# Shifted-window attention and channel mixing on one core: another order of the groups in the first stage's strip pipeline

## The chip, the cores and the metric

One core of one Trainium2 chip. The metric is device time in microseconds of the whole kernel, one launch, as a median of runs. Engines: TensorE (PE in the profile, its weight loads PEld), VectorE (DVE), ScalarE (ACT), GpSimd (POOL) and SyncE (SP), which issues nearly all DMAs.

## The reference

All in fp32. The input x is 16 images of 96 channels by 56x56. Layer 0 is a Swin block, layer 1 a channel mixing by cosine-normalised queries and keys.

```python
# layer 0, windows of 7x7, image rolled by 3, 12 heads of 8
xn   = layernorm(tokens(x)) * w + b
win  = windows(roll(xn, -3))                       # 49 tokens each
q, k, v = split(win @ qkv_w.T + qkv_b); q = q * 8**-0.5
attn = softmax(q @ k.T + rel_pos_bias + shift_mask)
xres = x + roll(unwindow((attn @ v) @ proj_w.T + proj_b), 3)
h    = gelu(layernorm(xres) @ fc1_w.T + fc1_b) @ fc2_w.T + fc2_b
X    = xres + h
# layer 1, per image
Xn   = (X - mean) * rsqrt(var + 1e-5) * gamma + beta
Q, K, V = w_in @ Xn
A    = sum over pixels of cos(K) * V
out  = w_out @ (A * cos(Q)) + b_out + X
```

## The kernel before, in words

The first stage does layer 0 and writes its result to a scratch tensor in HBM (y). The second stage reads it back image by image and does layer 1; the change doesn't touch it.

The first stage works on strips: one strip is 7 rows of one image, 56 columns, so 8 windows of 49 tokens, 392 tokens. There are 16 x 8 = 128 strips. All engines run the same software pipeline, `halves` (L192): half g, for g from 0 to 131, does one phase of each of five strips. Halves come in pairs, with e = g % 2 for the parity; 8 are unrolled at the head, 6 at the end, and a loop of two halves does the rest. `live(g - n, STRIPS)` says whether strip g - n exists. Within a half the order of each engine's work is written out by hand, in its own `half`, and engines meet at semaphores alone. In half g:

- strip g: SyncE has loaded it (xl, rolled) in the half before; TensorE transposes it to tokens (`to_tokens`, L819), VectorE takes LayerNorm statistics and centres it (`ln_stats`, L472), GpSimd multiplies by the root (`inv_root`, `normalised`), TensorE transposes it back (`to_channels`, L827), ScalarE copies it to window order (`to_windows`, xh), and TensorE makes the keys (`project(wk, ...)`, L832), which ScalarE spreads by head in three copies (`spread_keys`, L720);
- strip g-1: the query product (`project(wq, ...)`), V (`values`, L836, 32 small matmuls), and the scores of two halves of the windows (`attend(0)`, `attend(1)`, L857, 32 small matmuls each); VectorE adds the bias (`biased_scores`, L487) and takes row maxima (L498), GpSimd subtracts them (`shift`, L365), ScalarE takes the exponential (`exponentials`, L686);
- strip g-2: TensorE transposes the probabilities (`transposed_probs`, L869, four times 6), ScalarE copies them (`transposed`, L690), TensorE multiplies by V (`weighted_values`, L878, 96 small matmuls, twice), VectorE divides by the sums (`normed_outputs`), TensorE transposes the output (`to_output_channels`);
- strip g-3: the out projection (`out_project`, L853), VectorE's residual x2 = projection + xr (`residual`, L534), where xr is the same strip of x, loaded a second time by SyncE; then the second LayerNorm's transposes and statistics;
- strip g-4: the second LayerNorm's root and product on GpSimd, transposes to channels, three fc1 blocks (`mlp_up`, L844) with gelu on ScalarE, fc2 (`mlp_down`, six matmuls), the MLP residual (`mlp_residual`, L541, the last item of VectorE's half), and SyncE's store to y (`store_strip`, L278).

The buffers xl, xr, x2 and xo hold two strips, one for each parity. PSUM is 8 banks: 0 to 3 hold scores and then transposed probabilities, 4 to 7 are shared by everything else, so a group that writes one of these waits for the reader of the last use. `BV`, `BX`, `BT_` (L142) are the banks of the weighted values and of the output's transposes.

SyncE's queue has one order too. In half g it waits for `ln1_tok` and loads xl of strip g+1, then loads xr, then stores strip g-4; the store begins with

```python
sp.wait_ge(mlp_out, t + 1)       # in store_strip(t, e), L284
```

and `mlp_out` is counted by `mlp_residual` of that strip. An even strip (e = 0) takes two DMAs for each load or store (53 and 3 columns, as the image is rolled), an odd one four, since its rows may wrap around too. The residual waits for all pieces of its strip:

```python
dve.wait_ge(xr_loaded[e], (t // 2 + 1) * (64 if e else 32))   # in residual(bank, t, e), L536
```

TensorE's half before, in order: output transposes 1, xl to tokens, four groups of probability transposes of which the first two here, query product, V, out projection, xt2 to channels, scores 0, weighted values 0, x2 to tokens, fc1 block 1, probability transposes (two groups), fc1 block 0, output transposes 0, fc1 block 2, xt1 to channels, scores 1, weighted values 1, key product, fc2.

Of the kernel before, what the change touches and what calls it, by code (L numbers as in the profile page):

```python
# [23 lines left out]
STRIPS = B * NW  # L24
# [27 lines left out]
def build(nc, x, wqkv_t, bqkv_row, wv_t, bv_col, wp_t, bp_row, fc1_t, b1_row, fc2_t, b2_col, n1w, n1b, n2w, n2b,  # L52
          rpb_t, gamma, beta, win_t, win, wout_t, bout, ident_c, mask6_c, maskv_c, maskg_c, amask_c, y, out):
    with ExitStack() as ctx:
# [87 lines left out]
        BV, BX, BT_ = 5, 6, 6  # L142
# [89 lines left out]
        def _(sp):  # L232
# [60 lines left out]
            def half(g, e):  # L293
# [44 lines left out]
        def _(pool):  # L338
# [31 lines left out]
            def half(g, e):  # L370
                if live(g - 4, STRIPS):
                    normalised(xt2, rs2, ln2_centred, ln2_rstd, ln2_applied, g - 4)
# [10 lines left out]
                if live(g - 3, STRIPS):  # L383
                    inv_root(ve2, rs2, mv2, ln2_var, ln2_eps, ln2_rstd, g - 3)
# [33 lines left out]
        def _(dve):  # L418
# [129 lines left out]
            def half(g, e):  # L548
# [134 lines left out]
        def _(act):  # L683
# [45 lines left out]
            def half(g, e):  # L729
                if live(g - 3, STRIPS):  # L730
                    act.wait_ge(ao_tr[1], g - 2)
                    outputs(1)
                if live(g - 2, STRIPS):
                    act.wait_ge(probs_tr[0][0], g - 1)
                    transposed(0, 0)
                if live(g - 2, STRIPS):
# [5 lines left out]
                if live(g - 1, STRIPS):  # L742
                    act.wait_ge(v_proj, g)
                    token_values(6, 1 - e)
# [27 lines left out]
                if live(g - 1, STRIPS):  # L772
# [35 lines left out]
        def _(pe):  # L808
# [90 lines left out]
            def half(g, e):  # L899
# [3 lines left out]
                if live(g, STRIPS):  # L903
                    if live(g - 3, STRIPS):
                        pe.wait_ge(ao_normed[1], g - 2)
                    elif live(g - 5, STRIPS):
                        pe.wait_ge(gelu_done[0], g - 4)
                    elif live(g - 1, STRIPS):
                        pe.wait_ge(ln1_centred, g)
                    pe.wait_ge(xl_loaded[e], ((g) // 2 + 1) * (64 if e else 32))  # L910
                    to_tokens(5, xl[:, e], ln1_tok)
                if live(g - 2, STRIPS):
                    pe.wait_ge(biased[1], g - 1)
                    pe.wait_ge(probs[0], g - 1)
                    transposed_probs(0, 0)
                if live(g - 2, STRIPS):
                    pe.wait_ge(biased[1], g - 1)
                    transposed_probs(0, 1)
                if live(g - 1, STRIPS):
                    if live(g - 5, STRIPS):  # L920
                        pe.wait_ge(mlp_out, g - 4)
                    elif live(g - 2, STRIPS):
                        pe.wait_ge(q_ready, g - 1)
                    project(wq, 4, q_proj)
                if live(g - 1, STRIPS):
                    if live(g - 3, STRIPS):
                        pe.wait_ge(ao_ready[1], g - 2)
                    elif live(g - 2, STRIPS):
                        pe.wait_ge(v_ready, g - 1)
                    values(6)  # L930
                if live(g - 3, STRIPS):
                    if live(g - 1, STRIPS):
                        pe.wait_ge(k_ready, g)
                    elif live(g - 4, STRIPS):
                        pe.wait_ge(ln2_centred, g - 3)
                    pe.wait_ge(ao_ready[1], g - 2)
                    out_project(7)
                if live(g - 4, STRIPS):
                    if live(g - 1, STRIPS):
                        pe.wait_ge(q_ready, g)  # L940
                    elif live(g - 5, STRIPS):
                        pe.wait_ge(mlp_out, g - 4)
                    pe.wait_ge(ln2_applied, g - 3)
                    to_channels(4, xt2, xh2_tr)
# [11 lines left out]
                if live(g - 2, STRIPS):  # L956
                    if live(g - 1, STRIPS):
                        pe.wait_ge(v_ready, g)
# [6 lines left out]
                    elif live(g - 5, STRIPS):  # L965
                        pe.wait_ge(gelu_done[0], g - 4)
                    pe.wait_ge(probs_t_ready[0][1], g - 1)
                    weighted_values(0, e)
                if live(g - 3, STRIPS):
                    pe.wait_ge(resid, g - 2)  # L970
                    to_tokens(7, x2[:, 1 - e], ln2_tok)
# [194 lines left out]
```

## Time and profile before

| | |
|---|---|
| median of 3 runs | 2629.41 us (2615.89 to 2668.39) |
| the profiled execution | 2624.78 us, of which span 2622.7 us |
| busy, share of span | PE 96%, PEld 70%, DVE 73%, ACT 71%, POOL 57% |
| mean granted TensorE clock | 0.980 |
| DMA | 98.34 MB, 37 GB/s over the span; the 16 engines busy 22.9% |

The first stage runs to about 2027 us, the second from there. Times in rows are microseconds from the start of the span, those of one instruction in nanoseconds where the header says so. A timeline row gives the start, the duration, the engine, the line, the tiles as out<-in, how many instructions are merged, and in brackets the idle time of the engine before it with what ended it. SPq is the queue of SyncE.

### The profile page before, as it was taken

How to read it: one execution, taken by the hardware profiler on the slowest of the kernel's cores; microseconds unless marked ns; L12 is line 12 of the kernel's file. 1: busy time of each engine (PE TensorE's matmuls, PEld its weight loads, DVE VectorE, ACT ScalarE, POOL GpSimd, SP SyncE). 2: the span in 40 equal slices, each digit the busy share in tenths (PEclk: the TensorE clock that was granted, in tenths of full speed). 3: DMA queues.
4: the chain of work that ended last, by engine and by line, in shares of the span. 5: the costliest groups of instructions: out<-in, count | busy, mean ns of one | idle time of the engine just before them, and what ended most of it. 6: DMA issues, size and time to landing. Idle time of an engine off the chain costs nothing.

```text
span 2622.7 us, 117776 instructions
## 1 busy us (share of the span) xinstructions
PE 2525.0 (96%) x48516; PEld 1844.1 (70%) x48516; DVE 1906.5 (73%) x4751; ACT 1871.4 (71%) x3196; POOL 1483.2 (57%) x1448
## 2 busy tenths in 40 slices
PE   2999999999999999999999999999998899999997
PEld 1777777777777777777777777777775567777776
DVE  4777777777777777777777777777775567777774
ACT  1788888888888888888888888888885445555551
POOL 3555555555555555555555555555553567777773
PEclk9999999999999999999999999999999689999997
DMA  2122222222222222222222222222222122222221
GB/s 32 22 30 30 32 28 28 31 31 28 30 32 28 28 31 30 28 31 31 28 29 31 30 28 32 30 28 30 31 29 41 37 68 74 73 73 73 71 56 47
DMA packets 556717, 98.34 MB, mean 37 GB/s; under 512 B 542235, under 2 KB 555069, under 8 KB 555118
## 3 DMA queue, kind: packets, MB, share of 16 engines
q1 hardware_dynamic: 556142, 97.42, 22.9%
q8 instruction: 45, 0.74, 0.1%
q0 software_dynamic: 512, 0.04, 0.0%
q14 instruction: 18, 0.15, 0.0%
HBM read 58.72 MB, written 38.54 MB: 37 GB/s over the span
## 4 chain that ended last, share of the span: by engine, by line
issue 39%; POOL 32%; PE 24%; DVE 2%; SPq 1%; ACT 0%; POOLq 0%; DMA 0%; DVEq 0%
POOL s_b L367 14%; PE ps L1087 10%; POOL rs L355 9%; POOL xt L361 6%; PE ps L1055 3%; PE ps L1045 3%; PE ps L1064 2%; POOL ve L353 2%; SPq L273 1%; PE ps L872 1%; PE ps L845 1%; PE ps L850 1%; PE ps L888 1%; PE ps L833 1%; PE ps L864 0%
## 5 line engine op out<-in xcount | busy, mean ns | idle before, releaser
L367 POOL TENSOR_TENSOR s_b<-s_b,mx 113x1176 f32<-113x1176 f32 x256 | 559.9, 2187 | 803.0 <-DVE mx L498 803.0
L491 DVE TENSOR_TENSOR s_b<-ps,bmt 113x1176 f32<-113x1176 f32 x256 | 354.4, 1384 | 136.9 <-PE ps L864 136.8
L692 ACT COPY pts<-ps 113x588 f32<-113x588 f32 x512 | 318.4, 648 | 78.2 <-PE ps L872 66.0
L872 PEld LDWEIGHTS ps<-ident,s_b 113*113 113x113 f32 x3072 | 337.7, 180 | 37.9 <-issue 10.9
L872 PE MATMUL ps<-ident,s_b 113*113 113x113 f32 x3072 | 352.0, 265 | 0.3 <-DVE s_b L491 0.3
L498 DVE TENSOR_REDUCE mx<-s_b 113x24 f32<-113x1176 f32 x256 | 350.1, 1368 | 0.1
L888 PEld LDWEIGHTS ps<-vtok,pts 49*49 49x49 f32 x24576 | 305.4, 122 | 56.9 <-issue 56.7
L688 ACT ACTIVATE s_b<-s_b 113x1176 f32<-113x1176 f32 x256 | 310.1, 1211 | 48.9 <-POOL s_b L367 48.9
L888 PE MATMUL ps<-vtok,pts 49*49 49x9 f32 x24576 | 329.1, 189 | 1.0 <-issue 1.0
L845 PE MATMUL ps<-xh,fc 97*128 97x392 f32 x768 | 323.3, 503 | 1.2 <-ACT xh L714 1.2
L792 ACT ACTIVATE sq<-ps 98x384 f32<-98x384 f32 x256 | 125.5, 490 | 267.9 <-PE ps L1087 256.4
L1087 PE MATMUL ps<-win_ts,xn 96*98 96x288 f32 x1024 | 289.9, 429 | 22.0 <-DVE xn L616 21.6
L705 ACT ACTIVATE hid<-ps 128x392 f32<-128x392 f32 x384 | 190.8, 497 | 126.2 <-PE ps L845 123.0
L355 POOL TENSOR_TENSOR rs<-ve,mhalf 98x4 f32<-98x4 f32 x256 | 265.4, 1037 | 21.3
L850 PE MATMUL ps<-hid,fc 128*96 128x392 f32 x768 | 274.2, 492 | 1.2 <-ACT hid L705 1.2
L539 DVE TENSOR_TENSOR x<-ps,xr 96x392 f32<-96x392 f32 x128 | 71.9, 562 | 234.1 <-PE ps L854 234.1
L1087 PEld LDWEIGHTS ps<-win_ts,xn 96*98 96x98 f32 x1024 | 167.7, 174 | 93.4 <-issue 27.3
L361 POOL TENSOR_TENSOR xt<-xt,rs 98x384 f32<-98x384 f32 x256 | 211.5, 826 | 38.0
L395 POOL TENSOR_TENSOR rqk<-sse,mhalf 98x8 f32<-98x8 f32 x128 | 220.4, 1722 | 10.7
L850 PEld LDWEIGHTS ps<-hid,fc 128*96 128x96 f32 x768 | 124.7, 163 | 125.8 <-issue 106.0
L409 POOL TENSOR_TENSOR kv<-kvs 98x384 f32<-98x384 f32 x128 | 127.8, 998 | 140.6 <-ACT kvs L795 140.6
L829 PEld LDWEIGHTS ps<-ident,xt 98*96 98x96 f32 x1024 | 108.0, 126 | 124.9 <-issue 98.3
(104 smaller groups left out, 4577.5 us busy)
## 6 DMA issues: line engine op xcount, KB each, us to landing
xi<-y_scratch SPq DMA_DIRECT2D x16, 1176.0 KB, 7.2
out<-ob SPq DMA_DIRECT2D x128, 147.0 KB, 1.9
xl<-x SPq DMA_DIRECT2D x64, 139.1 KB, 3.4
xr<-x SPq DMA_DIRECT2D x64, 139.1 KB, 2.4
y_scratch<-xo SPq DMA_DIRECT2D x64, 139.1 KB
xl<-x SPq DMA_DIRECT2D x64, 79.5 KB, 2.0
xr<-x SPq DMA_DIRECT2D x64, 79.5 KB, 2.7
y_scratch<-xo SPq DMA_DIRECT2D x64, 79.5 KB, 1.9
```

What stands on the lines that cost most here:

```text
L355: nc.gpsimd.tensor_tensor(rs[:], ve[:], mhalf[0:BT, 0:PAIRS], ALU.pow).then_inc(rstd, 1)
L361: nc.gpsimd.tensor_tensor(xt[:], xt[:], rs[:].unsqueeze(2).to_broadcast([BT, PAIRS, C]), ALU.mult).then_inc(applied, 1)
L367: nc.gpsimd.tensor_tensor(rows, rows, mx[:, a].unsqueeze(2).to_broadcast([PR, 2 * NH, Q]), ALU.subtract).then_inc(shifted[a], 1)
L491: nc.vector.tensor_tensor(s_b[:, a].rearrange("p u (i j) k -> p (u i) j k", j=NJ)[:, :, :, 0:Q], ps[0:PR, 0:NJ, 0:2 * SP_].rearrange("p j ...
L498: nc.vector.tensor_reduce(mx[:, a], s_b[:, a].rearrange("p u h k -> p (u h) k")[:, :, 0:Q], AX.X, ALU.max).then_inc(rowmax[a], 1)
L688: nc.scalar.activation(rows, rows, ACT.Exp).then_inc(probs[a], 1)
L692: nc.scalar.copy(pts[:, u], ps[0:PR, 2 * u:2 * u + 2, 0:HP * PT_].rearrange("k b (c q) -> k b c q", q=ODD)[:, :, :, 0:Q]).then_inc(probs_t ...
L845: nc.tensor.matmul(ps[:, bank, 0:TOK], fc1[0:C + 1, j * 128:(j + 1) * 128], xh2[0:C + 1, :], start=True, stop=True).then_inc(fc1_done[j], 1)
L850: ins = nc.tensor.matmul(ps[0:C, bank, 0:TOK], fc2[:, j], hid[:, j], start=(j == 0), stop=(j == NF - 1))
L872: ins = nc.tensor.transpose(ps[0:PR, 2 * u + p // HP, p % HP * PT_:p % HP * PT_ + PR], s_b[:, a, u].rearrange("p h k -> p (h k)")[:, 2 * p ...
L888: ins = nc.tensor.matmul(ps[w * ODD:w * ODD + Q, BX if t else BV, at:at + VD], pts[k, u, p // HP, 2 * (p % HP) + w], vtok[k, e, win_ + w, ...
L1087: ins = nc.tensor.matmul(ps[0:BT, S0 + q, 0:3 * C], xn[:, b, a:a + BT], win_ts[:], start=True, stop=True)
```

## The change

The order of groups is another one on all engines, and with it go PSUM banks and the waits that guard them. On TensorE the first probability transposes are parted by the transposes of xl and xt2; the out projection stands behind the query product; V, the first scores and the first weighted values follow each other; fc1 block 2 follows block 1; the x2 transposes stand behind the second probability transposes; fc1 block 0 stands just ahead of the second scores. On VectorE the first row maximum comes ahead of the second LayerNorm's statistics. On GpSimd the second LayerNorm's root is done at the head of the next half. On ScalarE `exponentials(0)` and `spread_keys` go from the end of a half to the head of the next, and the gelus and copies follow TensorE's order. On SyncE half g loads xr of strip g-3 where it loaded that of strip g-2. No instruction is added or taken away. In the diff the variants for the pipeline's ends are left out.

```diff
-BV, BX, BT_ = 5, 6, 6
+BV, BX, BT_ = 4, 5, 4
 AO_COL = 128
...
             sp.wait_ge(ln1_tok, g)
             load_strip(g + 1, 1 - e, xl, xl_loaded)
-        if live(g - 2, STRIPS):
-            if due(g - 2 - 1):
-                sp.wait_ge(resid, g - 2 - 1)
-            load_strip(g - 2, e, xr, xr_loaded)
+        if live(g - 3, STRIPS):
+            if due(g - 3 - 1):
+                sp.wait_ge(resid, g - 3 - 1)
+            load_strip(g - 3, 1 - e, xr, xr_loaded)
         if live(g - 4, STRIPS):
             store_strip(g - 4, e)
         if isinstance(g, int) and g == STRIPS:
...
                                 ALU.subtract).then_inc(shifted[a], 1)
     def half(g, e):
+        if live(g - 4, STRIPS):
+            inv_root(ve2, rs2, mv2, ln2_var, ln2_eps, ln2_rstd, g - 4)
         if live(g - 4, STRIPS):
             normalised(xt2, rs2, ln2_centred, ln2_rstd, ln2_applied, g - 4)
         if live(g - 2, STRIPS):
...
         if live(g - 1, STRIPS):
             pool.wait_ge(rowmax[0], g)
             shift(0)
-        if live(g - 3, STRIPS):
-            inv_root(ve2, rs2, mv2, ln2_var, ln2_eps, ln2_rstd, g - 3)
     halves(pool, half)
...
             ln_stats(5, st1, mv1, xt1, ln1_stats, ln1_var, ln1_eps, ln1_centred, g)
         if live(g - 3, STRIPS):
             dve.wait_ge(proj, g - 2)
-            residual(7, g - 3, 1 - e)
+            residual(6, g - 3, 1 - e)
         if live(g - 1, STRIPS):
             dve.wait_ge(scores[0], g)
             biased_scores(0, g - 1, 1 - e)
         if live(g - 2, STRIPS):
             dve.wait_ge(pv[0], g - 1)
             normed_outputs(0, g - 2)
-        if live(g - 3, STRIPS):
-            dve.wait_ge(ln2_tok, g - 2)
-            ln_stats(7, st2, mv2, xt2, ln2_stats, ln2_var, ln2_eps, ln2_centred, g - 3)
         if live(g - 1, STRIPS):
             if due(g - 1):
                 dve.wait_ge(shifted[0], g - 1)
             row_maximum(0, g - 1)
+        if live(g - 3, STRIPS):
+            dve.wait_ge(ln2_tok, g - 2)
+            ln_stats(7, st2, mv2, xt2, ln2_stats, ln2_var, ln2_eps, ln2_centred, g - 3)
         if live(g - 1, STRIPS):
             dve.wait_ge(scores[1], g)
             biased_scores(1, g - 1, 1 - e)
...
             row_maximum(1, g - 1)
         if live(g - 4, STRIPS):
             dve.wait_ge(fc2_done, g - 3)
-            mlp_residual(4, g - 4, e)
+            mlp_residual(6, g - 4, e)
         if isinstance(g, int) and g == STRIPS + STAGES - 1:
             channel_stats(0, 0, range(NW))
...
         nc.scalar.copy(qch[:, e], ps[:, bank, 0:TOK]).then_inc(q_ready, 1)
     def half(g, e):
+        if live(g - 2, STRIPS):
+            act.wait_ge(shifted[0], g - 1)
+            exponentials(0)
+        if live(g - 1, STRIPS):
+            act.wait_ge(k_proj, g)
+            spread_keys(7, 1 - e)
         if live(g - 3, STRIPS):
             act.wait_ge(ao_tr[1], g - 2)
             outputs(1)
         if live(g - 2, STRIPS):
             act.wait_ge(probs_tr[0][0], g - 1)
             transposed(0, 0)
+        if live(g - 4, STRIPS):
+            act.wait_ge(xh2_tr, g - 3)
+            mlp_inputs(7)
         if live(g - 2, STRIPS):
             act.wait_ge(probs_tr[0][1], g - 1)
             transposed(0, 1)
         if live(g - 1, STRIPS):
             act.wait_ge(q_proj, g)
             queries(4, 1 - e)
+        if live(g - 2, STRIPS):
+            act.wait_ge(shifted[1], g - 1)
+            exponentials(1)
         if live(g - 1, STRIPS):
             act.wait_ge(v_proj, g)
-            token_values(6, 1 - e)
-        if live(g - 2, STRIPS):
-            act.wait_ge(shifted[1], g - 1)
-            exponentials(1)
-        if live(g - 4, STRIPS):
-            act.wait_ge(xh2_tr, g - 3)
-            mlp_inputs(4)
+            token_values(7, 1 - e)
         if live(g - 4, STRIPS):
             act.wait_ge(fc1_done[1], g - 3)
-            gelu(1, 4)
+            gelu(1, 7)
+        if live(g - 4, STRIPS):
+            act.wait_ge(fc1_done[2], g - 3)
+            gelu(2, 6)
         if live(g - 2, STRIPS):
             act.wait_ge(probs_tr[1][0], g - 1)
             transposed(1, 0)
         if live(g - 2, STRIPS):
             act.wait_ge(probs_tr[1][1], g - 1)
             transposed(1, 1)
-        if live(g - 4, STRIPS):
-            act.wait_ge(fc1_done[0], g - 3)
-            gelu(0, 5)
         if live(g - 2, STRIPS):
             act.wait_ge(ao_tr[0], g - 1)
             outputs(0)
         if live(g, STRIPS):
             act.wait_ge(xh_tr, g + 1)
-            to_windows(7)
-        if live(g - 4, STRIPS):
-            act.wait_ge(fc1_done[2], g - 3)
-            gelu(2, 4)
-        if live(g - 1, STRIPS):
-            act.wait_ge(shifted[0], g)
-            exponentials(0)
-        if live(g, STRIPS):
-            act.wait_ge(k_proj, g + 1)
-            spread_keys(7, e)
+            to_windows(5)
+        if live(g - 4, STRIPS):
+            act.wait_ge(fc1_done[0], g - 3)
+            gelu(0, 6)
     halves(act, half)
...
         if live(g - 3, STRIPS):
             pe.wait_ge(ao_normed[1], g - 2)
             to_output_channels(1)
+        if live(g - 2, STRIPS):
+            pe.wait_ge(biased[1], g - 1)
+            pe.wait_ge(probs[0], g - 1)
+            transposed_probs(0, 0)
         if live(g, STRIPS):
...
             to_tokens(5, xl[:, e], ln1_tok)
-        if live(g - 2, STRIPS):
-            pe.wait_ge(biased[1], g - 1)
-            pe.wait_ge(probs[0], g - 1)
-            transposed_probs(0, 0)
+        if live(g - 4, STRIPS):
+                pe.wait_ge(k_ready, g)
...
+            pe.wait_ge(ln2_applied, g - 3)
+            to_channels(7, xt2, xh2_tr)
         if live(g - 2, STRIPS):
             pe.wait_ge(biased[1], g - 1)
             transposed_probs(0, 1)
-                pe.wait_ge(mlp_out, g - 4)
...
-            project(wq, 4, q_proj)
         if live(g - 1, STRIPS):
                 pe.wait_ge(ao_ready[1], g - 2)
...
-            values(6)
+            project(wq, 4, q_proj)
         if live(g - 3, STRIPS):
-                pe.wait_ge(k_ready, g)
+                pe.wait_ge(mlp_out, g - 4)
...
             pe.wait_ge(ao_ready[1], g - 2)
-            out_project(7)
-        if live(g - 4, STRIPS):
-                pe.wait_ge(q_ready, g)
...
-            pe.wait_ge(ln2_applied, g - 3)
-            to_channels(4, xt2, xh2_tr)
+            out_project(6)
+        if live(g - 1, STRIPS):
+                pe.wait_ge(xh2_ready, g - 3)
...
+            values(7)
...
             attend(0, 1 - e)
         if live(g - 2, STRIPS):
-                pe.wait_ge(v_ready, g)
+                pe.wait_ge(q_ready, g)
...
             weighted_values(0, e)
-        if live(g - 3, STRIPS):
-            pe.wait_ge(resid, g - 2)
-            to_tokens(7, x2[:, 1 - e], ln2_tok)
         if live(g - 4, STRIPS):
+                pe.wait_ge(v_ready, g)
...
             pe.wait_ge(xh2_ready, g - 3)
-            mlp_up(1, 4)
+            mlp_up(1, 7)
+        if live(g - 4, STRIPS):
+                pe.wait_ge(resid, g - 2)
...
+            mlp_up(2, 6)
...
             transposed_probs(1, 0)
...
             transposed_probs(1, 1)
-        if live(g - 4, STRIPS):
-                pe.wait_ge(ao_normed[0], g - 1)
...
-            mlp_up(0, 5)
+        if live(g - 3, STRIPS):
+                pe.wait_ge(gelu_done[1], g - 3)
...
+            pe.wait_ge(resid, g - 2)
+            to_tokens(7, x2[:, 1 - e], ln2_tok)
         if live(g - 2, STRIPS):
             pe.wait_ge(ao_normed[0], g - 1)
             to_output_channels(0)
-        if live(g - 4, STRIPS):
-            pe.wait_ge(gelu_done[1], g - 3)
-            mlp_up(2, 4)
         if live(g, STRIPS):
-                pe.wait_ge(ln2_centred, g - 2)
+                pe.wait_ge(ao_normed[0], g - 1)
...
             pe.wait_ge(ln1_applied, g + 1)
-            to_channels(7, xt1, xh_tr)
+            to_channels(5, xt1, xh_tr)
+        if live(g - 4, STRIPS):
+            pe.wait_ge(gelu_done[2], g - 3)
+            mlp_up(0, 6)
...
             attend(1, 1 - e)
         if live(g - 2, STRIPS):
             pe.wait_ge(ao_ready[0], g - 1)
-                pe.wait_ge(gelu_done[0], g - 3)
+                pe.wait_ge(xh_ready, g + 1)
...
             weighted_values(1, e)
         if live(g, STRIPS):
+                pe.wait_ge(ln2_centred, g - 2)
...
             project(wk, 7, k_proj)
         if live(g - 4, STRIPS):
-            pe.wait_ge(gelu_done[2], g - 3)
-            mlp_down(4)
+            pe.wait_ge(gelu_done[0], g - 3)
+            mlp_down(6)
```

## Rows read from the trace of the kernel before

**Rows 1.** Waits of TensorE from 140 to 1900 us: us in total, times, longest.
```profile
PE ps L888 <- issue: 0.6, 1, 0.6
```

**Rows 2.** Timeline of one strip on TensorE.
```profile
1007.21 0.36 PE L895 MATMUL ps<-ident,ao_t 113*96 113x113 f32 x2
1007.41 0.49 PE L823 MATMUL ps<-ident,xl 96*98 96x96 f32 x4
1007.74 1.37 PE L872 MATMUL ps<-ident,s_b 113*113 113x113 f32 x12
1008.95 0.84 PE L833 MATMUL ps<-xh,wq 97*128 97x392 f32 x2
1009.71 0.94 PE L839 MATMUL ps<-wv,xh 97*49 97x48 f32 x32
1010.58 0.90 PE L854 MATMUL ps<-ao,wp 97*96 97x392 f32 x2
1011.32 0.50 PE L829 MATMUL ps<-ident,xt 98*96 98x98 f32 x4
1011.75 0.74 PE L864 MATMUL ps<-kex,qch 32*49 32x147 f32 x32
...
1013.64 0.54 PE L823 MATMUL ps<-ident,x 96*98 96x96 f32 x4
1014.01 0.85 PE L845 MATMUL ps<-xh,fc 97*128 97x392 f32 x2
1014.70 1.35 PE L872 MATMUL ps<-ident,s_b 113*113 113x113 f32 x12
1015.89 0.84 PE L845 MATMUL ps<-xh,fc 97*128 97x392 f32 x2
1016.56 0.36 PE L895 MATMUL ps<-ident,ao_t 113*96 113x113 f32 x2
...
1019.75 0.93 PE L833 MATMUL ps<-xh,wk 97*128 97x392 f32 x2
1020.51 2.14 PE L850 MATMUL ps<-hid,fc 128*96 128x392 f32 x6
```

**Rows 3.** Timeline of the same strip on VectorE.
```profile
1007.51 0.56 DVE L545 TENSOR_TENSOR xo<-ps,x 96x392 f32<-96x392 f32 x1 [0.48 <-PE ps L850]
...
1012.97 1.39 DVE L491 TENSOR_TENSOR s_b<-ps,bmt 113x1176 f32<-113x1176 f32 x1 [0.62 <-PE ps L864]
...
1022.83 0.56 DVE L545 TENSOR_TENSOR xo<-ps,x 96x392 f32<-96x392 f32 x1 [0.41 <-PE ps L850]
```

**Rows 4.** Waits of SyncE's queue over the span.
```profile
SPq L288 <- DVE xo L545: 1184.9, 128, 26.0
```

**Rows 5.** Timeline of the same strip, ScalarE's copies of the keys.
```profile
1021.79 1.51 ACT L723 ACTIVATE kex<-ps,kmask 128x392 f32<-128x392 f32 x3
```

**Rows 6.** Timeline of SyncE's queue: loads of xr in two halves.
```profile
1014.11 0.32 SPq L261 DMA_DIRECT2D xr<-x  x1
...
1026.63 0.32 SPq L261 DMA_DIRECT2D xr<-x  x1
...
1028.34 0.35 SPq L263 DMA_DIRECT2D xr<-x  x1
```

**Rows 7.** DMA issues: count, KB each, median us from issue to landing.
```profile
xl<-x SPq DMA_DIRECT2D x64, 139.1 KB, 3.4
xr<-x SPq DMA_DIRECT2D x64, 139.1 KB, 2.4
...
xr<-x SPq DMA_DIRECT2D x64, 3.4 KB, 1.8
```

**Rows 8.** Timeline on TensorE at the head of the second stage.
```profile
2057.61 2.16 PE L1087 MATMUL ps<-win_ts,xn 96*98 96x288 f32 x8
...
2064.86 4.16 PE L1087 MATMUL ps<-win_ts,xn 96*98 96x288 f32 x8 [4.33 <-DVE xn L616]
```

**Rows 9.** Busy time by stretch: PE, PEld, DVE, ACT, POOL, then PEclk, DMA share, GB/s.
```profile
2004.20:2007.60 3.40, 3.40 (x15) 2.85 (x14) 1.66 (x10) 2.34 (x4) 1.68 (x3) 0.50 0.96 258
```

More of the change, by code:

```diff
@@ L915, in half @@
                     transposed_probs(0, 0)
+                if live(g, STRIPS):
+                    if live(g - 3, STRIPS):
+                        pe.wait_ge(ao_normed[1], g - 2)
+                    elif live(g - 1, STRIPS):
+                        pe.wait_ge(xh_ready, g)
+                    pe.wait_ge(xl_loaded[e], ((g) // 2 + 1) * (64 if e else 32))
+                    to_tokens(5, xl[:, e], ln1_tok)
+                if live(g - 4, STRIPS):
+                    if live(g - 1, STRIPS):
+                        pe.wait_ge(k_ready, g)
+                    else:
+                        pe.wait_ge(ln2_centred, g - 3)
+                    pe.wait_ge(ln2_applied, g - 3)
+                    to_channels(7, xt2, xh2_tr)
                 if live(g - 2, STRIPS):
@@ L924, in half @@
                     project(wq, 4, q_proj)
-                if live(g - 1, STRIPS):
[L926 to L929, printed above, removed]
-                    values(6)
-                if live(g - 3, STRIPS):
-                    if live(g - 1, STRIPS):
-                        pe.wait_ge(k_ready, g)
-                    elif live(g - 4, STRIPS):
-                        pe.wait_ge(ln2_centred, g - 3)
-                    pe.wait_ge(ao_ready[1], g - 2)
-                    out_project(7)
-                if live(g - 4, STRIPS):
-                    if live(g - 1, STRIPS):
-                        pe.wait_ge(q_ready, g)
-                    elif live(g - 5, STRIPS):
-                        pe.wait_ge(mlp_out, g - 4)
-                    pe.wait_ge(ln2_applied, g - 3)
-                    to_channels(4, xt2, xh2_tr)
+                if live(g - 3, STRIPS):
+                    if live(g - 5, STRIPS):
+                        pe.wait_ge(mlp_out, g - 4)
+                    elif live(g - 4, STRIPS):
+                        pe.wait_ge(resid, g - 3)
+                    pe.wait_ge(ao_ready[1], g - 2)
+                    out_project(6)
+                if live(g - 1, STRIPS):
+                    if live(g - 4, STRIPS):
+                        pe.wait_ge(xh2_ready, g - 3)
+                    else:
+                        pe.wait_ge(k_ready, g)
+                    values(7)
                 if live(g - 1, STRIPS):
@@ L964, in half @@
                         pe.wait_ge(ao_normed[1], g - 2)
-                    elif live(g - 5, STRIPS):
-                        pe.wait_ge(gelu_done[0], g - 4)
+                    elif live(g - 1, STRIPS):
+                        pe.wait_ge(xh_ready, g)
                     pe.wait_ge(probs_t_ready[0][1], g - 1)
                     weighted_values(0, e)
-                if live(g - 3, STRIPS):
-                    pe.wait_ge(resid, g - 2)
-                    to_tokens(7, x2[:, 1 - e], ln2_tok)
                 if live(g - 4, STRIPS):
+                    if live(g - 1, STRIPS):
+                        pe.wait_ge(v_ready, g)
+                    else:
+                        pe.wait_ge(xh2_ready, g - 3)
                     pe.wait_ge(xh2_ready, g - 3)
-                    mlp_up(1, 4)
+                    mlp_up(1, 7)
+                if live(g - 4, STRIPS):
+                    if live(g - 3, STRIPS):
+                        pe.wait_ge(resid, g - 2)
+                    elif live(g - 5, STRIPS):
+                        pe.wait_ge(mlp_out, g - 4)
+                    mlp_up(2, 6)
                 if live(g - 2, STRIPS):
@@ L1000, in half @@
                     to_output_channels(0)
-                if live(g - 4, STRIPS):
-                    pe.wait_ge(gelu_done[1], g - 3)
-                    mlp_up(2, 4)
-                if live(g, STRIPS):
-                    if live(g - 3, STRIPS):
-                        pe.wait_ge(ln2_centred, g - 2)
-                    elif live(g - 1, STRIPS):
-                        pe.wait_ge(k_ready, g)
-                    pe.wait_ge(ln1_applied, g + 1)
-                    to_channels(7, xt1, xh_tr)
+                if live(g, STRIPS):
+                    if live(g - 2, STRIPS):
+                        pe.wait_ge(ao_normed[0], g - 1)
+                    else:
+                        pe.wait_ge(ln1_centred, g + 1)
+                    pe.wait_ge(ln1_applied, g + 1)
+                    to_channels(5, xt1, xh_tr)
+                if live(g - 4, STRIPS):
+                    pe.wait_ge(gelu_done[2], g - 3)
+                    mlp_up(0, 6)
                 if live(g - 1, STRIPS):
@@ L1029, in half @@
                 if live(g, STRIPS):
+                    if live(g - 3, STRIPS):
+                        pe.wait_ge(ln2_centred, g - 2)
+                    elif live(g - 4, STRIPS):
+                        pe.wait_ge(gelu_done[1], g - 3)
+                    elif live(g - 1, STRIPS):
+                        pe.wait_ge(v_ready, g)
                     pe.wait_ge(xh_ready, g + 1)
```

24 lines of the change are left out of this document (7 added, 17 removed).

## The prediction

> **What bounds the kernel now.** I read the busy shares first, then the waits of TensorE, then one strip as a timeline by engine, then SyncE's queue and the DMA issues. TensorE is busy 96% of the span, and the reader is to check that this is real and not the modelled ends of matmuls: in the waits view for 140 to 1900 us, some 115 strips, TensorE waits once, for 0.6 us [rows 1]. So from the pipeline's filling to its draining a strip costs what TensorE's instructions cost, and the timeline of one strip gives the step of each group from the start of its first matmul to the start of the next group's [rows 2]: query product 0.76, V 0.87, out projection 0.74, transposes to channels 0.43, and so on, 15.3 us a strip. Every other engine sits idle for part of it: VectorE waited 0.48 us for fc2 and 0.62 us for the scores [rows 3]. SyncE is the one to look at for this change. In the waits of its queue it stood 1184.9 us in 128 waits, 9.3 us a strip, at line 288, for the MLP residual (xo, line 545) of the strip that it is to store [rows 4]. It costs nothing now, because what is queued behind that store, the loads of xl and xr, is wanted much later.
>
> **The change on TensorE.** A step depends on what the group does before and after, so the old steps price the new order [rows 2].
> - Query product: 0.76 when the small tiles of V follow it. An fc1 pair of the same width with a transpose behind it takes 0.67 (1015.89 to 1016.56). Before the out projection I take 0.67: -0.09.
> - Out projection: 0.74 first after V; now with V behind it, as the query product had: 0.75. +0.01. V keeps 0.87: scores follow it instead of the projection, again another tile shape.
> - Both transposes to channels: 0.43 before the scores, now before a transpose or fc1. Four transposes with transposes behind them take 0.33 (1007.41 to 1007.74), with their 98 columns 0.34: -0.09 each.
> - x2's transposes: 0.37 first after the weighted values, now 0.33: -0.04. fc1 block 1: 0.69, now first after the weighted values, where the key product takes 0.76: +0.07. fc1 block 0, now before the second scores: 0.67 to 0.76, +0.09.
> - Probability transposes in two parts: nothing (1.21 in all).
>
> The sum is -0.14 a strip, some -17 us over 124 steady strips: 0.7%.
>
> **New waits that stay covered.** New banks and places add waits for ScalarE, VectorE and GpSimd. I laid the new order out on these steps. The tightest of the moved ones is the transpose of xt2, which now needs the spread keys out of bank 7. In the old trace the keys' three copies end at 1023.30, 3.55 us after the key product's start at 1019.75 [rows 2, 5]; in the new order the transpose comes 0.76 (k) + 2.0 (fc2: its 2.32 to the MLP residual less the 0.30 by which the next half begins ahead of that) + 0.20 + 0.60 + 0.33 = 3.89 us after it [rows 2, 3]. That holds with 0.3 us even if exponentials(0) stands ahead of the keys as it did. GpSimd's second LayerNorm root moves from the end of one half to the head of the next: the same instructions in the same succession. VectorE's row maximum ahead of the LayerNorm statistics brings the shift, and with it exponentials(0), earlier. I price all of these at nothing; were the 0.3 us missing, it would be some tenths a strip on a cover of 15.3, under 40 us.
>
> **The change on SyncE is the term that decides.** xr of strip g-2 was loaded in half g, a whole half ahead of its residual; now half g loads xr of strip g-3, and VectorE's half g adds it as its second item. SyncE's order within a half stays: xl, xr, store. So in front of xr stands the store of the half before, which waits for mlp_out, and that is the very last instruction of VectorE's half before. The cover of a whole half, 15 us, is gone. Count from M, the end of that MLP residual (1007.51+0.56 = 1008.07 and 1022.83+0.56 = 1023.39 [rows 3]).
> - Odd strips: four stores, four xl, then xr. The first xr issue came at 1014.11, M+6.04 [rows 6]. An odd strip's own xr is four pieces, whose first and last issue are 1028.34-1026.63 = 1.71 apart [rows 6]. The last piece, 3.4 KB, lands 1.8 after its issue [rows 7]. M+9.55.
> - Even strips: two stores, two xl, then xr at 1026.63, M+3.24 [rows 6]. Landing of the 139.1 KB piece: 2.4 by the xr row, 3.4 by the xl row [rows 7], so M+5.64 or M+6.64. I take 6.64: xr will stand right behind an equal piece of xl, as xl now stands right behind an equal piece of the store; where the xr row's 2.4 was measured, an odd strip's smaller pieces were ahead of it.
>
> The Trainium skill says in "DMA: Bandwidth & Descriptors", section "Queues, rings and completion order", that each DMA engine takes the descriptors of one ring in their order. By that rule xr can't pass the xl ahead of it and the value is 6.64; by the xr row alone it is 5.64 and the sum below is 62 us less. The rows agree with the rule in so far as xl, behind its equal, lands the later of the two.
>
> When would it cost nothing? TensorE's half began at 1007.21, M-0.86 [rows 2, 3]. From there to the second probability transposes are 0.20+1.21+0.33+0.34+0.67+0.75+0.87+1.89 (scores and weighted values)+0.76+0.67 = 7.69: M+6.83. These transposes wait for the biased scores, which on VectorE stand behind the residual. Residual 0.56 (the MLP residual's time, an addition of the same 96x392), biased scores 1.39, and 0.34 from their end (1014.36) to the transposes' first matmul (1014.70) [rows 2, 3]: 2.29 us. So xr would have to land by M+4.54. It is 2.1 late in even strips and 5.0 in odd ones, and fc1 block 2 waits for the residual too (bank 6).
>
> **The new cycle.** mlp_out releases the store, then xr, the residual, the biased scores, the second probability transposes, the rest of TensorE's half, and the next mlp_out. The last part: from these transposes to fc2 was 5.81 us (1014.70 to 1020.51); without fc1 block 2 (-0.67), with x2's transposes (+0.33), +0.09 and -0.09 it is 5.47; then 2.32 (1020.51 to 1022.83 [rows 2, 3]) to the MLP residual and its 0.56: 8.35. Odd 9.55+2.29+8.35 = 20.19, even 6.64+2.29+8.35 = 17.28, together 37.47 for a pair of strips against 30.6: +6.87. Over 62 steady pairs +426 us. VectorE is nearly even with it on that last stretch, which I leave at nothing.
>
> **TensorE's clock.** fc1 block 1 is over at about M+6.25, and block 2 follows the residual at M+10.45 in odd strips, M+7.54 in even ones: TensorE stands still 4.2 and 1.3 us, where it never stood still before. At the head of the second stage it waited 4.33 us, and the same eight matmuls took 4.16 us after it and 2.16 before it, as at half the clock [rows 8]. In the draining of the first stage the granted clock was 0.50 (1.2 GHz) for 3.4 us, while these probability transposes and an fc1 pair ran [rows 9]. At half clock 1 us does about 0.52 us of such work. A fall of 3.4 us costs 1.6; one over the whole last part of 8.35 us costs 4.0. I take 2.4, nearer the first, whose groups are ours. One fall a pair, in the odd strip: 62 x 2.4 = +149.
>
> **Forecast.** The sum goes against the profiled execution's 2624.8 us (4.6 under the median of the runs shown, 2629.4): 2624.8+426+149 = 3200 us. The -17 us of the order are inside, as the new steps stand in the cycle.
>
> **Rivals.**
> 1. *The loads come in time.* If xr landed by M+4.54, only TensorE's order would count: 2625-17 = 2608, not slower. For it: SyncE idles 9.3 us a strip. Against it: it idles in the very wait that stands ahead of xr, and even the best landing, M+5.64, is 1.1 late. Chance 3%.
> 2. *The cycle without a fall of the clock*: 2624.8+426 = 3051; with even strips at 5.64, 2989. For it: one 4.33 us wait in another stage is little evidence. 22%.
> 3. *The clock falls in both strips of a pair*: 2624.8+426+298 = 3349. For it: 1.3 us of standing and some 0.5 us more between block 2 and the transposes. Against: a shorter wait than any that I have a price for. 27%. The Trainium skill, "TensorE: Matmul & The Clock Gate", section "HAM oscillation — how this bites in real kernels", tells of a loop whose DMA waits bring the clock down in every round; by that rule it would be this case or the forecast and not rival 2. Rows 8 agree for one wait.
> 4. *Something else stops first*, such as GpSimd or ScalarE in the new order, with a time near no sum above: 3%.
>
> The forecast has 45%. The range from 2990 to 3380 takes in both landings of xr, no fall and two falls. Slower by over 2% (about what a measurement of this kernel can tell): 0.96; within 2%: 0.03; faster: 0.01.
>
> **What would show it.** Right: SyncE's issues of xr some 6 and 3.2 us after the MLP residual as before, and now "x <- DMA xr" as the largest wait of VectorE, about 3 to 7 us a strip; TensorE idle before fc1 block 2 and before the second probability transposes; strips alternating near 17 and 20 us or more; a granted clock well under 0.98 in the first stage; q and out projection steps of 0.67 and 0.75. Wrong: a steady strip of 15.1 us with TensorE never waiting, so that the xr loads are hidden; or a wait on ScalarE or GpSimd in place of VectorE's. A clock near 1.0 together with the alternation would mean rival 2.

## The result, and the profile after

The changed kernel takes 3207.49 us (median of 4 runs, 3161.46 to 3221.18), the kernel before beside it 2630.31 us. Two of these four runs (3214.28 and 3221.18 us) and one of the four before (2668.39) are in a slower state, so the ratio of two kernels, and every difference between two further down, is taken from the means of the other runs, here 3181 and 2626 us. The ratio is 1.2116, 95% interval 1.1917 to 1.2315: slower by about a fifth. The profiled execution is that of 3221.18 us; it has a span of 3219.1 us at a mean granted clock of 0.88.

First the waits of TensorE from 140 to 2400 us, which answer to [rows 1], then the largest waits of VectorE in the same stretch and the first one of SyncE's queue over the span, which answers to [rows 4] (us in total, times, longest).

```profile
PE ps L845 <- DVE x L539: 253.7, 114, 3.7
PE ps L872 <- DVE s_b L491: 7.3, 20, 0.4
```
```profile
DVE x L539 <- DMA xr<-x: 627.0, 113, 7.0
DVE st L474 <- PE ps L823: 152.0, 217, 1.2
```
```profile
SPq L288 <- DVE xo L545: 1798.3, 128, 28.5
```

TensorE, which had waited for 0.6 us in all, now stands still ahead of an fc1 group for VectorE's residual x2, and VectorE stands still for the DMA that brings xr: 627.0 us in 113 strips, 5.5 us a strip. SyncE waits longer than before, and for the same thing, the MLP residual.

Two strips on TensorE, which answer to [rows 2]. The columns are start, duration, engine, line, operation, tiles, and the idle time ahead.

```profile
1511.44 0.77 PE L872 MATMUL ps<-ident,s_b 113*113 113x113 f32 x6
1512.04 0.84 PE L833 MATMUL ps<-xh,wq 97*128 97x392 f32 x2
1512.72 0.82 PE L854 MATMUL ps<-ao,wp 97*96 97x392 f32 x2
1513.47 0.94 PE L839 MATMUL ps<-wv,xh 97*49 97x48 f32 x32
1514.34 0.74 PE L864 MATMUL ps<-kex,qch 32*49 32x147 f32 x32
1515.01 1.28 PE L888 MATMUL ps<-vtok,pts 49*49 49x9 f32 x96
1516.22 0.93 PE L845 MATMUL ps<-xh,fc 97*128 97x392 f32 x2
1518.15 1.68 PE L845 MATMUL ps<-xh,fc 97*128 97x392 f32 x2 [0.99 <-DVE x L539]
1519.61 2.48 PE L872 MATMUL ps<-ident,s_b 113*113 113x113 f32 x12
...
1527.61 2.14 PE L850 MATMUL ps<-hid,fc 128*96 128x392 f32 x6
...
1535.84 0.93 PE L845 MATMUL ps<-xh,fc 97*128 97x392 f32 x2
1540.13 1.68 PE L845 MATMUL ps<-xh,fc 97*128 97x392 f32 x2 [3.37 <-DVE x L539]
1541.60 2.49 PE L872 MATMUL ps<-ident,s_b 113*113 113x113 f32 x12
```

The two waits are those of an even and an odd strip, 0.99 and 3.37 us. What follows each runs at half speed: an fc1 pair 1.68 us where it took 0.85, the probability transposes 2.48 where they took 1.35. The steps that the prediction set for the new order stand at full clock: query product 0.68, out projection 0.75, V 0.87.

The same two strips on VectorE, which answer to [rows 3], and the loads of xr in SyncE's queue, which answer to [rows 6].

```profile
1510.32 0.56 DVE L545 TENSOR_TENSOR xo<-ps,x 96x392 f32<-96x392 f32 x1 [0.41 <-PE ps L850]
...
1517.53 0.56 DVE L539 TENSOR_TENSOR x<-ps,xr 96x392 f32<-96x392 f32 x1 [4.32 <-DMA xr<-x]
1518.01 1.37 DVE L491 TENSOR_TENSOR s_b<-ps,bmt 113x1176 f32<-113x1176 f32 x1
...
1529.88 0.56 DVE L545 TENSOR_TENSOR xo<-ps,x 96x392 f32<-96x392 f32 x1 [0.48 <-PE ps L850]
...
1539.51 0.56 DVE L539 TENSOR_TENSOR x<-ps,xr 96x392 f32<-96x392 f32 x1 [6.70 <-DMA xr<-x]
```
```profile
1514.15 0.32 SPq L261 DMA_DIRECT2D xr<-x  x1
1514.64 0.78 SPq L263 DMA_DIRECT2D xr<-x  x1
1530.47 0.34 SPq L288 DMA_DIRECT2D y_scratch<-xo  x1
...
1535.86 0.32 SPq L261 DMA_DIRECT2D xr<-x  x1
...
1537.57 0.35 SPq L263 DMA_DIRECT2D xr<-x  x1
```

With M the end of the MLP residual (1510.88 and 1530.44), the first xr issue is at M+3.27 and M+5.42, and the residual begins at M+6.65 and M+9.07. The busy time by stretch (columns as in [rows 9]) shows the clock behind an odd strip's wait of 3.59 us, which ended at 1499.37: half of full speed, 1.2 GHz, in the last part of the wait and for some 5 us behind it, then full.

```profile
1499.00:1500.80 1.80, 1.43 (x2) 0.64 (x3) 1.80 (x3) 0.00 (x0) 0.00 (x0) 0.50 0.00 0
1500.80:1504.50 3.70, 3.70 (x23) 3.70 (x23) 2.47 (x7) 1.92 (x4) 1.61 (x1) 0.52 0.00 0
1504.50:1518.00 13.50, 12.65 (x329) 8.70 (x327) 7.47 (x23) 10.99 (x17) 6.96 (x8) 1.00 0.26 33
```

### The profile page after: what moved, and what is told of

Its sections match the earlier page's. It is cut to its first block, busy times and chain, and to the rows that moved or that the text cites. A ratio compares the mean times of both kernels' runs of the same rounds, so it can differ in the third digit from the quotient of the medians.

```text
span 3219.1 us, 117805 instructions
## 1 busy us (share of the span) xinstructions
PE 2827.6 (88%) x48516; PEld 2037.4 (63%) x48516; DVE 1912.8 (59%) x4751; ACT 1927.0 (60%) x3196; POOL 1495.4 (46%) x1448
## 4 chain that ended last, share of the span: by engine, by line
PE 58%; SPq 17%; DMA 10%; DVE 7%; issue 6%; POOL 0%; ACT 0%; DVEq 0%; POOLq 0%
DMA xr<-x 10%; PE ps L845 9%; PE ps L872 9%; PE ps L850 8%; PE ps L1095 8%; SPq L261 7%; PE ps L888 5%; SPq L263 4%; PE ps L833 3%; SPq L288 3%; PE ps L864 3%; PE ps L1063 3%; SPq L290 3%; PE ps L1053 3%; DVE xo L545 2%
## 5 line engine op out<-in xcount | busy, mean ns | idle before, releaser
L845 PE MATMUL ps<-xh,fc 97*128 97x392 f32 x768 | 447.8, 674 | 285.8 <-DVE x L539 284.5
L872 PEld LDWEIGHTS ps<-ident,s_b 113*113 113x113 f32 x3072 | 453.3, 232 | 108.6 <-DVE s_b L491 107.6
L872 PE MATMUL ps<-ident,s_b 113*113 113x113 f32 x3072 | 492.3, 319 | 9.1 <-DVE s_b L491 8.3
L692 ACT COPY pts<-ps 113x588 f32<-113x588 f32 x512 | 331.6, 649 | 192.3 <-PE ps L872 176.7
L845 PEld LDWEIGHTS ps<-xh,fc 97*128 97x128 f32 x768 | 145.4, 236 | 370.3 <-DVE x L539 363.1
L474 DVE BATCH_NORM_STATS2 st<-ps 98x6 f32<-98x96 f32 x1024 | 193.9, 252 | 176.5 <-PE ps L823 176.5
## 6 DMA issues: line engine op xcount, KB each, us to landing
xl<-x SPq DMA_DIRECT2D x64, 139.1 KB
xr<-x SPq DMA_DIRECT2D x64, 139.1 KB, 3.1
y_scratch<-xo SPq DMA_DIRECT2D x64, 139.1 KB
```

The lines of the kernel that those rows point to most:

```text
L692: nc.scalar.copy(pts[:, u], ps[0:PR, 2 * u:2 * u + 2, 0:HP * PT_].rearrange("k b (c q) -> k b c q", q=ODD)[:, :, :, 0:Q]).then_inc(probs_t ...
L845: nc.tensor.matmul(ps[:, bank, 0:TOK], fc1[0:C + 1, j * 128:(j + 1) * 128], xh2[0:C + 1, :], start=True, stop=True).then_inc(fc1_done[j], 1)
L872: ins = nc.tensor.transpose(ps[0:PR, 2 * u + p // HP, p % HP * PT_:p % HP * PT_ + PR], s_b[:, a, u].rearrange("p h k -> p (h k)")[:, 2 * p ...
```

## The experiments

The parts of the cycle are compared in one table further down; it is the mean over strips 20 to 119 of each trace.

**Undo the late load alone.** In the changed kernel, SyncE's half:

```diff
-                if live(g - 3, STRIPS):
-                    if due(g - 3 - 1):
-                        sp.wait_ge(resid, g - 3 - 1)
-                    load_strip(g - 3, 1 - e, xr, xr_loaded)
+                if live(g - 2, STRIPS):
+                    if due(g - 2 - 1):
+                        sp.wait_ge(resid, g - 2 - 1)
+                    load_strip(g - 2, e, xr, xr_loaded)
```

> The changed kernel with one line of it undone: SyncE loads xr of strip g-2 in half g again. Theory (the late load of xr is the whole loss, through SyncE's wait for the MLP residual): the cover of a half is back, TensorE waits for nothing in the steady part, the granted clock is 1.0 there, a strip takes 15.27 - 0.13 = 15.1 us, and the time is about 2610 us, some 15 us under the kernel before. Rival (the new order or its banks cost time themselves, a wait on ScalarE or GpSimd): 2700 us or more, with such a wait in the list.

Measured: 2612.57 us, a ratio to the kernel before of 0.9927 (0.9902 to 0.9951). All waits of TensorE from 140 to 1900 us, and one strip on it:

```profile
PE ps L888 <- issue: 2.0, 4, 1.3
PE ps L872 <- issue: 0.9, 1, 0.9
```
```profile
1009.46 0.84 PE L833 MATMUL ps<-xh,wq 97*128 97x392 f32 x2
1010.13 0.82 PE L854 MATMUL ps<-ao,wp 97*96 97x392 f32 x2
1010.88 0.94 PE L839 MATMUL ps<-wv,xh 97*49 97x48 f32 x32
...
1013.63 1.58 PE L845 MATMUL ps<-xh,fc 97*128 97x392 f32 x4
1015.06 1.35 PE L872 MATMUL ps<-ident,s_b 113*113 113x113 f32 x12
```

So the new order itself, with all its banks and waits on the other engines, gains 0.7%, and the whole loss goes when one moved load is put back. The steps are the predicted ones: query product 0.67, out projection 0.75, fc1 blocks 1 and 2 together 1.43 (0.76 and 0.67). No wait on ScalarE or GpSimd appears. This kernel is the fastest of the three, by 0.7% against the kernel before.

**The late load alone, in the old order.** The same lines the other way round, in the kernel before.

> The kernel before with only that one line changed: xr of strip g-3 in half g. Theory: the same cycle as in the changed kernel, with the last part of it a little longer, since TensorE's old order has fc1 block 2 behind the second probability transposes (5.81 us from these to fc2 where the new order has 5.47): some 20 to 50 us above the changed kernel, 3200 to 3260 us, VectorE waiting 5 to 6 us a strip for xr, the clock near 0.88. Rival (the loss comes of the late load and the new order together): clearly under 3100 us.

Measured: 3270.75 us, ratio 1.2453 (1.2405 to 1.2502): 89 us above the changed kernel where 20 to 50 were expected. VectorE waited 797.1 us for xr in 126 strips, 6.3 us a strip. The load is the cause in either order; the new order softens it. The last part of the cycle, which the expectation went by, does not hold the difference in strips with a fall: the table below has 10.39 and 9.80 us there, against 10.38 and 9.93. It has the difference ahead of that: even strips took xr 0.4 us later, and odd ones took 0.6 us more from the residual to the probability transposes (2.65 against 2.05), between which the old order has x2's transposes and fc1 block 1.

**xr ahead of xl in the queue.** In the changed kernel the two loads of SyncE's half change places, so that xr stands right behind the store and its wait.

```diff
-                if live(g + 1, STRIPS) and due(g):
-                    sp.wait_ge(ln1_tok, g)
-                    load_strip(g + 1, 1 - e, xl, xl_loaded)
                 if live(g - 3, STRIPS):
...
                     load_strip(g - 3, 1 - e, xr, xr_loaded)
+                if live(g + 1, STRIPS) and due(g):
+                    sp.wait_ge(ln1_tok, g)
+                    load_strip(g + 1, 1 - e, xl, xl_loaded)
```

> The changed kernel with the loads of xr put ahead of those of xl in SyncE's half; the wait for the MLP residual still stands ahead of both. Theory (what counts is how late after the MLP residual xr lands, and SyncE's issues ahead of it are part of that): the first xr issue comes where the first xl issue stood, M+3.4 less some tenths in odd strips and M+1.85 in even ones, xr lands at about M+6.5 and M+5.2, the cycle is 17 and 15.7 us without a fall of the clock; 2765 us with the clock up throughout, 2880 with a fall in every odd strip. Rival (the DMAs land at a time that SyncE's order does not set, or the clock sets the length): no change from 3207 us.

Measured: 2951.13 us, ratio 1.1221 (1.1169 to 1.1272). The direction is right, the size is not: 71 us above the upper of the two times. The clock fell in 33 of 50 odd strips, and in 26 of 50 even ones, where no fall was expected. Odd strips took xr at M+6.5 as expected. Even ones took it at M+6.4, though it was issued 1.4 us earlier than in the changed kernel:

```profile
1534.91 0.56 DVE L545 TENSOR_TENSOR xo<-ps,x 96x392 f32<-96x392 f32 x1 [0.38 <-PE ps L850]
```
```profile
1535.95 0.34 SPq L288 DMA_DIRECT2D y_scratch<-xo  x1
1536.46 0.39 SPq L290 DMA_DIRECT2D y_scratch<-xo  x1
1537.35 0.34 SPq L261 DMA_DIRECT2D xr<-x  x1
1537.86 0.39 SPq L263 DMA_DIRECT2D xr<-x  x1
```

Here M is 1535.47, so xr is issued at M+1.88. In an even strip SyncE's issues set only a small part of the landing: 1.4 us earlier at the one is 0.4 us earlier at the other.

**xr alone behind the store.** As the last one, and xl is held back until the residual is done.

```diff
-                    sp.wait_ge(ln1_tok, g)
+                    if live(g - 3, STRIPS):
+                        sp.wait_ge(resid, g - 2)
+                    else:
+                        sp.wait_ge(ln1_tok, g)
                     load_strip(g + 1, 1 - e, xl, xl_loaded)
```

> As the run with xr ahead of xl, and xl held back until the residual is done, so that xr shares the DMA engines with the store alone. It is to settle why that run's even strips took xr at M+6.3 and not at M+5.2. Theory A (the loads of xl, issued right behind, share the engines and hold xr up): even strips get xr at about M+5.2 to 5.7, odd ones at M+6.4 as there; cycles without a fall 15.7 to 16.1 and 16.8 us; the time falls from 2951 to about 2850 us. Theory B (xr lands when the store's and its own packets are through, whatever comes behind): M+6.3 again and 2950 us.

Measured: 2925.87 us, ratio 1.1174 (1.1116 to 1.1231). Even strips took xr at M+6.1, odd ones at M+6.5: nearly all theory B. Sharing with xl costs 0.25 us. A 139.1 KB load right behind a 139.1 KB store lands some 4 us after its issue. The DMA columns of one even strip of this run (M = 1168.40, store issued at 1168.88, xr at 1170.28) say where that time goes: 93 GB/s from 1169.30 to 1170.90, which is the store, 5 GB/s to 1171.40, then 52 GB/s to 1174.30, which is the load alone; the residual starts at 1174.41. So it is the load's own transfer, and not the wait for the store to be through, that is long: in the kernel before, behind smaller pieces, the DMA engines moved 146 GB/s in the second us after such an issue (1014.11). Why it runs slower here was not settled.

**The store half a strip later.** The changed kernel keeps its late load, but half g stores strip g-5, and one store stands behind the loop.

```diff
-                if live(g - 4, STRIPS):
-                    store_strip(g - 4, e)
+                if live(g - 5, STRIPS):
+                    store_strip(g - 5, 1 - e)
...
             halves(sp, half)
+            store_strip(STRIPS - 1, 1)
```

> The changed kernel with its late load of xr kept (strip g-3 in half g), but the store put off by a half: SyncE's half g stores strip g-5 instead of g-4, one last store behind the loop. Theory (what makes xr late is the wait for the MLP residual that stands ahead of it in SyncE's queue, not its place in the program): when SyncE reaches that store, the residual that it waits for is that of the half before, long counted, so the queue runs half a strip ahead and xr lands in time; no wait of TensorE, clock 1.0 in the steady part, about 2612 us as with the early xr. Rival (a load named in the same half as its use is late anyway, by the time to land and the issues ahead of it): some 2800 us or more.

Measured: 2618.93 us, ratio 0.9939 (0.9902 to 0.9976). SyncE's queue and VectorE in one strip:

```profile
1006.27 0.34 SPq L288 DMA_DIRECT2D y_scratch<-xo  x1
...
1010.23 0.32 SPq L261 DMA_DIRECT2D xr<-x  x1
...
1021.46 0.34 SPq L288 DMA_DIRECT2D y_scratch<-xo  x1
```
```profile
1008.82 0.56 DVE L540 TENSOR_TENSOR x<-ps,xr 96x392 f32<-96x392 f32 x1 [0.65 <-PE ps L855]
...
1023.91 0.56 DVE L540 TENSOR_TENSOR x<-ps,xr 96x392 f32<-96x392 f32 x1 [0.60 <-PE ps L855]
```

xr issued at 1010.23 is used at 1023.91, 13.7 us later, and the residual waits for the out projection again. One step of the theory is not borne out: the store's wait is not over when SyncE reaches it. SyncE still stood 1176.4 us in 128 waits for the MLP residual, as in the kernel before (1184.9). What changed is what stands behind each wait: the loads issued after it are now wanted by a residual one strip later. So a load named in the half of its use need not be late; it is late when the wait ahead of it ends only with the MLP residual just before that use.

**TensorE's wait filled with work.** In the changed kernel, ahead of fc1 block 1; the result is overwritten by that block.

```diff
+                    if live(g - 3, STRIPS):
+                        for _ in range(1 if e else 5):
+                            nc.tensor.matmul(ps[0:C, 7, 0:TOK], wp[0:C + 1, :], xh2[0:C + 1, :],
+                                             start=True, stop=True)
                     mlp_up(1, 7)
```

> The changed kernel with extra work for TensorE in the stretch where it waits for the residual: five matmul pairs of the out projection's shape (0.67 us each) in halves with an odd strip's residual, one pair in the others, ahead of fc1 block 1, written to a bank that block 1 overwrites. Nothing of the result changes. Theory (part of the loss is the clock that falls while TensorE stands still): with 3.4 and 0.7 us of that time filled the clock stays up, the strips alternate near 17.0 and 19.5 us, and the time falls by 150 to 220 us to about 3000 us although work was added. Rival (the clock does not matter, or falls anyway for the small tiles): 3200 us or more.

Measured: 3072.06 us, ratio 1.1676 (1.161 to 1.1742): 114 us less than the changed kernel, where 150 to 220 were expected, with 383 matmul pairs more (five in each of 64 halves, one in each of 63). The odd strips take 19.44 us, with no fall of the clock in 50; in the even ones it still fell in 15 of 50, which is some of what is missing.

**Filled more.** Two pairs for even strips, `range(2 if e else 5)`.

> As the run with the filled wait, with two matmul pairs in place of one in the halves of even strips, where the clock still fell in 15 of 50. Theory (the clock falls for the time in which TensorE stands still): those falls go, the strips alternate at 17.5 and 19.4 us, about 3030 us, 40 us under that run although 62 pairs are added. Rival (it falls for something else): 3070 to 3100 us.

Measured: 3039.18 us, ratio 1.1572 (1.1529 to 1.1616): another 30 us less with 63 pairs more. No strip of the 100 has a fall; the busy time from 140 to 1900 us has a granted clock of 1.00:

```profile
140.00:1900.00 1760.00, 1707.76 (x34037) 1166.22 (x34019) 1079.15 (x2855) 1212.54 (x1903) 811.74 (x763) 1.00 0.20 25
```

So the clock's share of the changed kernel is at least 3181 - 3037 = 144 us, the 446 added pairs not counted.

**The parts of the cycle.** From the end of the MLP residual (M) to the residual's start, from there to the first matmul of the second probability transposes, from there to the end of the next MLP residual, and their sum, in us. A strip counts as one with a fall if it has over 0.5 us at half clock.

```
kernel                     strips        M to resid  to transp.  to next M  strip
changed                    even,  8 no fall    6.75     1.91       8.41     17.06
changed                    even, 42 fall       6.76     2.04      10.38     19.18
changed                    odd,  50 fall       9.04     2.05       9.93     21.02
early xr                   even, 50 no fall    2.93     3.88       8.32     15.13
old order, late xr         even, 46 fall       7.17     1.98      10.39     19.54
old order, late xr         odd,  50 fall       9.13     2.65       9.80     21.58
xr ahead of xl             even, 24 no fall    6.35     1.91       8.41     16.67
xr ahead of xl             odd,  17 no fall    6.48     1.91       8.45     16.84
xr alone                   even, 39 no fall    6.10     1.91       8.41     16.41
store later                even, 50 no fall    2.93     3.85       8.32     15.10
filled wait                odd,  50 no fall    9.07     1.91       8.46     19.44
filled more                even, 50 no fall    7.11     1.91       8.41     17.43
```

## Why the prediction came out as it did

*The place and the mechanism* were as predicted. xr stands behind SyncE's wait for the MLP residual; the load, not the order, is the loss (undone: 2612.57 us), and the wait for the MLP residual just before its use, not the half in which the load is named, makes it late (store later: 2618.93 us).

*The new order's gain*: predicted -0.14 us a strip and -17 us. By the table's measure the strip went from a mean of 15.27 us (15.22 even, 15.32 odd in the kernel before) to 15.16 (15.13 even, 15.20 odd with the early xr), 0.11 us less; in the whole time the gain is 0.73%, some 19 us.

*The covered waits*: none appeared with the early load, so nothing on ScalarE or GpSimd had to be paid.

*The cycle without the clock* was mis-sized in two terms. Predicted were 17.28 and 20.19 us, 37.47 for a pair. Without a fall the strips take 17.06 (changed kernel) and 19.45 (the filled waits): 36.51. Odd strips took xr at M+9.04 and not M+9.55: their first store issue came at M+0.03 (1530.47) where in the kernel before it came 0.48 behind M. And residual, biased scores and hand-over took 1.91 and not 2.29. Most of that is the hand-over: in strips without a fall the transposes start 0.06 us behind the biased scores, not 0.34. The 0.34 was no hand-over at all: in the kernel before, TensorE came to these transposes straight from fc1 block 1, without a wait [rows 1, 2]. The rest is that VectorE's next instruction starts before the one ahead has ended: 1517.53 + 0.56 is 1518.09, and the biased scores began at 1518.01. The even landing, 6.64 predicted, was 6.75. The Trainium skill's rule of "DMA: Bandwidth & Descriptors", section "Queues, rings and completion order", that a DMA engine takes the descriptors of a ring in their order, had given the same side of that choice. The same section of the Trainium skill says that a later one may finish its write before an earlier one, so by that rule xr starts behind xl, but its landing ahead of it is not ruled out. The value agrees, but taking xl out of the way brought only 0.4 to 0.65 us, so what stands ahead of xr in the queue is the smaller part of it.

*The clock* is the step that failed in its form. Predicted was one fall a pair, in the odd strip, at 2.4 us. The clock fell in every odd strip of the 50 and in 42 of 50 even ones, at 21.02 - 19.45 = 1.57 and 19.18 - 17.06 = 2.12 us. Per pair, with the even strips that were spared, that is 1.57 + 0.84 x 2.12 = 3.35 us and not 2.4. That an odd strip's fall costs less fits with where it begins: in the odd strip's wait the granted clock was already 0.53 from 1538.40 to 1539.60, when TensorE had nothing to do, in the even strip's wait 0.91 from 1517.20 to 1518.15. The condition of rival 3 (a fall in both) held for most strips, but its 3349 us did not, as both the cycle and a fall are shorter than it reckoned.

Rival 3 was held down with the reason that an even strip's wait is shorter than any that the prediction had a price for. The trace of the kernel before says otherwise. The half-clock stretch that gave the price, 2004.20 to 2007.60 [rows 9], came behind a wait of TensorE of 0.59 us, the only one over 0.1 us from 1985 on:

```profile
2003.50 1.05 PE L845 MATMUL ps<-xh,fc 97*128 97x392 f32 x2 [0.59 <-ACT xh L714]
```

And at the head of the first stage the clock was at 0.52 from 86.00 to 93.00, when TensorE had waited once in the 10 us before, for 1.06 us.

So the forecast of 3200 us came out close by luck, because two errors cancel: the cycle is 0.96 us a pair shorter, the falls cost 0.95 more. 39.86 us a pair, less 30.54, times 62, on 2624.8 is 3203 us, where the execution that these parts are read from took 3221. The other executions, down to 3161 us, had a granted clock of up to 0.907 against 0.880, so fewer falls are likely there; no trace of them shows it. Rival 1 would have needed xr by M+4.54; it came 2.2 and 4.5 us later. Rival 2 asks for a clock near 1.0, and the filled waits show what that comes to, 3039 us with 446 pairs added, against its 3051.

"TensorE: Matmul & The Clock Gate", section "HAM oscillation — how this bites in real kernels", of the Trainium skill tells of a loop whose waits for DMA bring the clock down in every round. The changed kernel agrees in its odd strips (50 of 50) and in most of the even ones (42 of 50), and so does the run with the filled wait, 114 us less for more work.

## What to carry to other kernels

A DMA queue is an engine with an order: a store that waits for the last instruction of a stage holds up every load behind it, and its idle time is no slack for them. Before a load is moved closer to its use, find the wait that stands ahead of it in its queue, and count from what that wait is released by, issue by issue, to the landing. Where a stall on TensorE can't be removed, price the clock behind it too; here it was at least 144 of 556 us and could be taken back by idle work in the stall. And for that price look at every fall in the trace before, with the wait ahead of it, not at the longest wait alone.

## What the runs showed of the hardware that was not expected

The clock fell in 42 of 50 even strips of the changed kernel, whose longest wait of TensorE was 0.71 to 1.35 us, 1.10 in the mean. In the 8 without a fall it was 0.91 to 1.25 us, 1.10 in the mean too, so the length of the wait does not tell the two apart. And two more: an even strip's 139.1 KB of xr landed at nearly the same time after M whether it was issued at M+3.27 or at M+1.88 (6.75 and 6.4), and in the strip of the run with xr alone the load's own transfer took 2.9 of the 4.1 us from its issue; and an even strip of the run with two added pairs took 0.37 us more than one without a fall (17.06 to 17.43) and was spared the 2.12 of a fall.
